# Routing tables with pairs of tiles innermost, 576-byte rows, reordered weight loads, and three smaller moves in a macaron MoE block on one core

**Trace summary.** How to read it: one execution, slowest core, us unless ns; L and a number is a source line. 1 busy time by engine, 2 the same in 40 slices (tenths; PEclk the granted TensorE clock), 3 DMA queues, 4 the chain that set the end, 5 groups by cost and what they waited for, 6 DMA issues and landing times.

```text
span 573.1 us, 13796 instructions
## 1 busy us (share of the span) xinstructions
PE 491.9 (86%) x4171; PEld 344.1 (60%) x4171; DVE 387.4 (68%) x1046; ACT 340.5 (59%) x765; POOL 293.1 (51%) x408
## 2 busy tenths in 40 slices
PE   8679999998788999999999999968078689779991
PEld 4348999983345555555555555535044358779991
DVE  6815777764686788988988888796036437857770
ACT  4115666641535688888888888945045466446650
POOL 9042444406897667676756457623710504554442
PEclk9977999998965799999999999998656979979997
DMA  8981222211000000000000000000100122223100
GB/s 220 232 237 34 62 67 66 54 38 37 12 21 21 7 11 13 7 11 13 12 7 2 3 4 2 3 2 20 52 15 2 39 53 63 62 61 92 47 31 0
DMA packets 28566, 24.88 MB, mean 43 GB/s; under 512 B 5651, under 2 KB 26042, under 8 KB 28240
## 3 DMA queue, kind: packets, MB, share of 16 engines
q1 hardware_dynamic: 23952, 15.52, 10.7%
q0 software_dynamic: 4544, 8.49, 5.4%
HBM read 14.65 MB, written 9.99 MB: 43 GB/s over the span
## 4 chain that ended last, share of the span: by engine, by line
PE 64%; DVE 12%; issue 7%; another core or an unknown queue 6%; ACT 5%; DMA 2%; POOL 1%; DVEq 1%; SPq 1%; ACTq 0%; POOLq 0%
PE PS L664 13%; PE PS L677 12%; PE PS L805 11%; PE PS L768 9%; PE PS L753 6%; DVE Smax L1453 5%; PE PS L738 3%; PE PS L790 3%; PE PS L835 2%; ACT QkT L892 2%; PE PS L654 1%; ACT Pt L993 1%; PE PS L815 1%; PE PS L823 1%
## 5 line engine op out<-in xcount | busy, mean ns | idle before, releaser
L1453 DVE TENSOR_REDUCE Smax<-PS 128x4 f32<-128x1024 f32 x128 | 156.2, 1223 | 68.4 <-PE PS L768 46.3
L993 ACT ACTIVATE Pt<-PS 128x1024 f32<-128x1024 f32 x128 | 128.5, 1033 | 21.2 <-remote 13.1
L664 PE MATMUL PS<-XsT,Ws 128*128 128x128 f32 x624 | 92.3, 293 | 4.1 <-issue 2.3
L768 PE MATMUL PS<-QkT 24*128 24x256 f32 x512 | 67.8, 344 | 27.2 <-issue 13.9
L677 PE MATMUL PS<-W,HsT 128*128 x624 | 86.0, 282 | 5.1 <-DVE Ys L1348 3.9
L933 ACT ACTIVATE HsT<-PS,Bs 128x128 f32<-128x128 f32 x156 | 48.7, 363 | 62.9 <-PE PS L664 59.7
L664 PEld LDWEIGHTS PS<-XsT,Ws 128*128 128x128 f32 x624 | 78.7, 198 | 9.2 <-ACT XsT L892 2.8
L768 PEld LDWEIGHTS PS<-QkT 24*128 24x128 f32 x512 | 43.1, 204 | 66.5 <-issue 30.0
L677 PEld LDWEIGHTS PS<-W,HsT 128*128 128x128 f32 x624 | 77.4, 195 | 8.1 <-issue 7.5
L805 PE MATMUL PS<-Pt,Vg 128*32 128x256 f32 x1024 | 78.4, 421 | 1.4 <-issue 0.9
L449 POOL DMA_INDIRECT Xs<-rows,TokI x39 | 39.1, 1002 | 62.2 <-DVE Ys L1348 28.8
(11 more groups left out here) (190 smaller groups left out, 719.5 us busy)
## 6 DMA issues: line engine op xcount, KB each, us to landing
AtCol<-slots SPq DMA_DIRECT2D x39, 65.5 KB, 1.8
mid<-Ys SPq DMA_DIRECT2D x39, 64.0 KB
rows<-XX SPq DMA_DIRECT2D x8, 260.0 KB, 9.6
XX<-x SPq DMA_DIRECT2D x8, 256.0 KB, 4.9
W<-w1T SPq DMA_DIRECT2D x1, 2048.0 KB, 8.2
W<-w2T SPq DMA_DIRECT2D x1, 2048.0 KB
QkT<-NmaxT SPq DMA_DIRECT2D x64, 4.0 KB
Xs<-rows,TokI POOLq DMA_INDIRECT x39
```

The costliest lines, as they stand in the source:

```text
L664: last = nc.tensor.matmul(PS[:, 2 + 2 * (n % 2) + c // 2, (c % 2) * P:(c % 2 + 1) * P], Ws[:, n % R_WS, c * P:(c + 1) * P], XsT[:, n % 2, ...
L768: last = nc.tensor.matmul(PS[:, max_bank(m, pair) + h % 2, tt * T:(tt + 1) * T], QkT[rows, m % R_QK, 0, tt * P:(tt + 1) * P], QkT[rows, m ...
L993: nc.scalar.activation(Pt[:, m % 2, 2 * pair:2 * pair + 2, :, :].rearrange("p h c t -> p (h c t)"), PS[:, score_bank(m, pair):score_bank(m ...
L1453: nc.vector.tensor_reduce(Smax[:, b % 2, :, at:at + 33:32].rearrange("p t h -> p h t"), PS[:, max_bank(m, pair):max_bank(m, pair) + 2, :]. ...
```

**Timings so far.**

- median of 3 runs: 576.37 us (575.4 to 576.39)
- profiled execution, its own time: 574.9 us
- its span, first to last instruction: 573.1 us
- mean granted TensorE clock: 0.902
- busy, share of the span: PE 86%, DVE 68%, PEld 60%, ACT 59%, POOL 51%
- experts(0): first to last tile (PE): 42.7 us to about 127 us
- chain that ended last, by engine: PE 64%, DVE 12%, issue 7%

**Computes.**

```python
def _L0_ffn_ref(x, Wr, br, W1, b1, W2, b2):
    xf = x.reshape(-1, D)                               # 4096 tokens x 128
    expert_idx = jnp.argmax(xf @ Wr.T + br, axis=-1)    # 8 experts, top 1
    h = jax.nn.relu(jnp.einsum('td,efd->etf', xf, W1) + b1[:, None, :])   # D_FF = 512
    y = jnp.einsum('etf,edf->etd', h, W2) + b2[:, None, :]
    out = y[expert_idx, jnp.arange(xf.shape[0])]
    return out.reshape(B, S, D)

x = x + 0.5 * _L0_ffn_ref(_layernorm(x), ...)    # first routing, first expert stage
x = x + _L0_attn_ref(_layernorm(x), ...)         # 16 sequences of 256 tokens, 16 heads of 8
x = x + 0.5 * _L0_ffn_ref(_layernorm(x), ...)    # second routing, second expert stage
```

**Patch.** The one-hot tables get a new layout. They were `[column or tile, token tile]` with the 32 token tiles innermost; they become `[pair of token tiles, column or tile, 2]`. The full-size constants that they were compared with (`ColAll`, `TileAll`, made by GpSimd in buffers shared with the attention) go away; the comparison broadcasts `Col` and `Tile`, which hold each number twice. `AtCol` is written in two halves, and `invert` begins its first 16 matmuls after the first half. A row of `XX` becomes 144 values (576 bytes) instead of 131, and a row of `rows` 144 instead of 130 (520 bytes). The SyncE queue now issues half of W1, the eight stores to `rows`, B2, the other half of W1, and W2 in two halves; the attention's small loads and one store to `slots` follow the store of the fourth tile of the first expert stage. DVE's halving of B2 waits for B2 alone. The second routing's lot 0 does its norm, logits, one-hot, pick and scan one step sooner. GpSimd executes one more DRAIN between placing lots 0 and 1 and the second expert stage's scatters.

```diff
+N_PAIR = N_TILES // 2
+ROW_STEP = P + 16
-POOL_NORM_AT = 42
-POOL_LOGITS_AT = 45
+POOL_NORM_AT = 41
+POOL_LOGITS_AT = 44
-INVERSE_AT = {44: 0, 57: 1}
+INVERSE_AT = {43: 0, 57: 1}
-HOT_AT = {47: 0, 57: 1}
-PICK_AT = {48: 0, 57: 1}
-SEEN_AT = {49: 0, 57: 1}
+HOT_AT = {46: 0, 57: 1}
+PICK_AT = {47: 0, 57: 1}
+SEEN_AT = {48: 0, 57: 1}
+LATE_LOADS = 3
...
-    rows = nc.dram_tensor("rows", [N_TILES * P, P + 2], F32).ap()
+    rows = nc.dram_tensor("rows", [N_TILES * P, ROW_STEP], F32).ap()
...
-        XX = sb("XX", [P, N_TILES, ROW])
+        XX = sb("XX", [P, N_TILES, ROW_STEP])
...
-        Col = sb("Col", [P, P], BF16)
+        Col = sb("Col", [P, P, 2], BF16)
+        Tile = sb("Tile", [P, S_TILES, 2], BF16)
-        AtCol = sb("AtCol", [P, P, N_TILES], BF16)
-        AtTile = sb("AtTile", [P, S_TILES, N_TILES], BF16)
-        Ids = sb("Ids", [P, 2, S_TILES, N_TILES], BF16)
+        AtCol = sb("AtCol", [P, N_PAIR, P, 2], BF16)
+        AtTile = sb("AtTile", [P, N_PAIR, S_TILES, 2], BF16)
+        Ids = sb("Ids", [P, N_PAIR, 2, S_TILES, 2], BF16)
...
-            sp.dma_start(W1[:], w1T).then_inc(w1_in, 16)
+            half = N_EXP * D_FF // 2
+            sp.dma_start(W1[:, 0:half], w1T[:, 0:half]).then_inc(w1_in, 16)
+            sp.wait_ge(const_done, N_CONST)
             sp.wait_ge(ln_shift, 1)
             for c in range(N_CHUNK):
                 a, b = c * CH, (c + 1) * CH
-                sp.dma_start(row_tiles[:, a:b, :], XX[:, a:b, 0:P + 2]).then_inc(rows_out[c], 16)
-            for dst, src in ((W2, w2T), (B2, b2.partition_broadcast(P))):
-                sp.dma_start(dst[:], src).then_inc(w2_in, 16)
-            (G8, Cos, Sin, Wqkv in two parts, Wp in 16 parts, slots<-Sent: loaded here)
+                sp.dma_start(row_tiles[:, a:b, :], XX[:, a:b, :]).then_inc(rows_out[c], 16)
+            sp.dma_start(B2[:], b2.partition_broadcast(P)).then_inc(b2_in, 16)
+            sp.dma_start(W1[:, half:], w1T[:, half:]).then_inc(w1_in, 16)
+            for a in (0, half):
+                sp.dma_start(W2[:, a:a + half], w2T[:, a:a + half]).then_inc(w2_in, 16)
+            def late_loads():
+                (the same 21 loads and the store slots<-Sent)
             for s in range(S_TILES):
                 sp.wait_ge(y_ready, s + 1)
                 sp.dma_start(mid[s * P:(s + 1) * P, :], Ys[:, s % R_YS, :]).then_inc(y_kept[s % R_YS], 16)
+                if s == LATE_LOADS:
+                    late_loads()
...
-            nc.gpsimd.iota(TileAll, [[1, S_TILES], [0, N_TILES]], ...)
-            nc.gpsimd.iota(ColAll, [[1, P], [0, N_TILES]], ...)
+            nc.gpsimd.iota(Tile[:], [[1, S_TILES], [0, 2]], ...)
+            nc.gpsimd.memset(XX[:, :, ROW:ROW_STEP], 0.0).then_inc(const_done, 1)
...
             for i in range(2):
                 for j in range(*ROUTE_LOTS[i]):
                     place(i, j)
+            nc.gpsimd.drain()
...
             def invert():
                 pe.wait_ge(ids_ready, 2)
-                pe.wait_ge(at_col, 1)
                 for j in range(N_TILES):
-                    last = nc.tensor.matmul(PS[:, 3, 0:2 * S_TILES], AtCol[:, :, j],
-                                            Ids[:, :, :, j].rearrange("p a t -> p (a t)"),
+                    if j % COL_TILES == 0:
+                        pe.wait_ge(at_col, j // COL_TILES + 1)
+                    last = nc.tensor.matmul(PS[:, 3, 0:2 * S_TILES], AtCol[:, j // 2, :, j % 2],
+                                            Ids[:, j // 2, :, :, j % 2].rearrange("p a t -> p (a t)"),
...
-                    act.wait_ge(w1_in, 16)
+                    act.wait_ge(w1_in, 16 * 2)
...
-                wide = [P, S_TILES, N_TILES]
-                tt_(AtTile[:], TileAll, DivF[:].unsqueeze(1).to_broadcast(wide), ALU.is_equal).then_inc(at_tile, 1)
+                wide = [P, N_PAIR, S_TILES, 2]
+                tt_(AtTile[:], Tile[:].unsqueeze(1).to_broadcast(wide), pairs(DivF[:]).to_broadcast(wide), ALU.is_equal).then_inc(at_tile, 1)
                 dve.wait_ge(at_tile, 1)
-                tt_(Ids[:, 0, :, :], AtTile[:], FromEnd[:].unsqueeze(1).to_broadcast(wide), ALU.mult).then_inc(ids_ready, 1)
-                tt_(AtCol[:], ColAll, ModF[:].unsqueeze(1).to_broadcast([P, P, N_TILES]), ALU.is_equal).then_inc(at_col, 1)
+                tt_(Ids[:, :, 0, :, :], AtTile[:], pairs(FromEnd[:]).to_broadcast(wide), ALU.mult).then_inc(ids_ready, 1)
+                half = [P, N_PAIR // 2, P, 2]
+                for b in (slice(0, N_PAIR // 2), slice(N_PAIR // 2, N_PAIR)):
+                    tt_(AtCol[:, b], Col[:].unsqueeze(1).to_broadcast(half),
+                        pairs(ModF[:])[:, b].to_broadcast(half), ALU.is_equal).then_inc(at_col, 1)
...
-                dve.wait_ge(w2_in, 16 * 2)
+                dve.wait_ge(b2_in, 16)
                 ts_(B2[:], B2[:], 0.5, None, ALU.mult).then_inc(b2_ready, 1)
```

More of the change, by code:

```diff
@@ L158, in program @@
         Xs = sb("Xs", [P, R_XS, ROW])
-        Xs2 = AtCol[:].rearrange("p d j -> p (d j)").bitcast(F32)[:, 0:R_X2 * ROW].rearrange("p (u r) -> p u r", r=ROW)
+        Xs2 = AtCol[:].rearrange("p b d i -> p (b d i)").bitcast(F32)[:, 0:R_X2 * ROW].rearrange("p (u r) -> p u r", r=ROW)
         Xr = sb("Xr", [P, 2, P])
@@ L175, in program @@
         Rr = sb("Rr", [P, 2, SEQ_TILES * 2 * N_HEAD])
-        RotRn = sb("RotRn", [P, 2, 2, 2, SEQ_TILES, P])
-        Rot = RotRn[:, 0]
-        ColAll = RotRn[:].rearrange("p a u q t d -> p (a u q t d)").bitcast(BF16).rearrange("p (c j) -> p c j", j=N_TILES)
+        Rot = sb("Rot", [P, 2, 2, SEQ_TILES, P])
         RotB = sb("RotB", [P, 2, SEQ_TILES, P])
-        Rn = RotRn[:, 1].rearrange("p u q t (h d) -> p u (q t h) d", d=HD)
+        Rn = sb("Rn", [P, 2, SEQ_TILES * 2 * N_HEAD, HD])
         Zero = sb("Zero", [P, HD])
@@ L186, in program @@
         YuT = sb("YuT", [P, N_GRP, T])
-        TileAll = YuT[:].rearrange("p g t -> p (g t)").bitcast(BF16)[:, 0:S_TILES * N_TILES].rearrange("p (t j) -> p t j", j=N_TILES)
         Rden = sb("Rden", [P, SEQ_TILES * N_HEAD // 2, 2])
@@ L200, in program @@
         w2_in = sem("w2_in")
+        b2_in = sem("b2_in")
         rope_in = sem("rope_in")
@@ L303, in program @@
         TURN_BANKS, LGT_BANKS, LG_BANKS = (0, 1, 4), (2, 3), (6, 5)
+        COL_TILES = N_TILES // 2
         HIGH, LOW = ((0, slice(0, 3, 2)), (1, slice(0, 2))), ((0, 1), (1, 2))
@@ L373, in _ @@
                 a, b = c * CH, (c + 1) * CH
-                sp.dma_start(row_tiles[:, a:b, :], XX[:, a:b, 0:P + 2]).then_inc(rows_out[c], 16)
-            for dst, src in ((W2, w2T), (B2, b2.partition_broadcast(P))):
-                sp.dma_start(dst[:], src).then_inc(w2_in, 16)
[L377 to L386, removed]
+                sp.dma_start(row_tiles[:, a:b, :], XX[:, a:b, :]).then_inc(rows_out[c], 16)
[4 more added lines that the diff above has]
+            def late_loads():
+                for dst, src in ((G8, g_rms.partition_broadcast(P)), (Cos, rope_cos), (Sin, rope_sin)):
+                    sp.dma_start(dst[:], src).then_inc(rope_in, 16)
+                sp.dma_start(Wqkv[:, 0:2 * P], wqkvT[:, 0:2 * P]).then_inc(rope_in, 16)
+                sp.dma_start(Wqkv[:, 2 * P + N_EXP:3 * P + N_EXP], wqkvT[:, 2 * P:3 * P]).then_inc(rope_in, 16)
+                for g in range(N_GRP):
+                    for h in range(GH):
+                        at = 2 * GH * HD * (g // 2) + 2 * HD * h + HD * (g % 2)
+                        sp.dma_start(Wp[at:at + HD, 0:P], wpT[HD * (GH * g + h):HD * (GH * g + h + 1), :]).then_inc(wp_in, 16)
+                sp.dma_start(slots[N_EXP * CAP:N_EXP * CAP + P, :], Sent[:]).then_inc(sent_out, 16)
             for s in range(S_TILES):
@@ L422, in _ @@
         def _(pool):
-            nc.gpsimd.iota(Col[:], [[1, P]], channel_multiplier=0, allow_small_or_imprecise_dtypes=True).then_inc(const_done, 1)
-            nc.gpsimd.iota(TileAll, [[1, S_TILES], [0, N_TILES]], channel_multiplier=0, allow_small_or_imprecise_dtypes=True).then_inc(const_done, 1)
-            nc.gpsimd.iota(ColAll, [[1, P], [0, N_TILES]], channel_multiplier=0, allow_small_or_imprecise_dtypes=True).then_inc(const_done, 1)
+            nc.gpsimd.iota(Col[:], [[1, P], [0, 2]], channel_multiplier=0, allow_small_or_imprecise_dtypes=True).then_inc(const_done, 1)
+            nc.gpsimd.iota(Tile[:], [[1, S_TILES], [0, 2]], channel_multiplier=0, allow_small_or_imprecise_dtypes=True).then_inc(const_done, 1)
+            nc.gpsimd.memset(XX[:, :, ROW:ROW_STEP], 0.0).then_inc(const_done, 1)
             nc.gpsimd.iota(FromEnd[:], [[-1, N_TILES]], base=N_TILES, channel_multiplier=0, allow_small_or_imprecise_dtypes=True).then_inc(const_done, 1)
@@ L464, in place @@
                     slots, bass.IndirectOffsetOnAxis(ap=SlotI[:, j:j + 1], axis=0),
-                    XX[:, j, :], None,
+                    XX[:, j, 0:ROW], None,
                     bounds_check=N_EXP * CAP - 1, oob_is_err=False).then_inc(lot_out[i], 16)
@@ L702, in fill_const @@
```

(17 more changed lines are left out.)

**Predicted.** TensorE was taken to set the pace from about 56 us to the first expert stage's end, leaving gains only ahead of the first expert tile: 5.5 us there, booked as 576.4 - 5.4 = 571.0 us, range 567.5 to 574.5.

**Effect.** The kernel after takes 557.29 us, the median of ten runs (552.88 to 563.94); the kernel before, in the runs made beside it, 575.49 us (571.16 to 576.83). By the medians that is 18.2 us less, where 5.4 us were forecast. The profiled execution after took 556.34 us with a span of 554.5 us, against 573.1 us before, and a mean granted clock of 0.909 against 0.902.

The account below looks back on a forecast made before the run.

Parts of the forecast that it names:

- the front: Ahead of the first expert tile: experts begin near 37 us instead of 42.7, a gain of 5.5 us.
- the store of 520-byte rows: Storing `rows`, about 19.5 to 29 us: 147 to 179 GB/s; 576-byte rows at 300 GB/s take about 8 us, not 13.
- the small loads: The attention's loads leave the stretch ahead of the experts, helping W2 arrive at 34 to 35 us; no separate size.
- the backlog in front of the gathers: DMA ahead of the experts: backlog nearly gone, first gather issued at about 33 us, landing in some 2.5 us.
- The token numbers: Ahead of the first gather: TensorE starts after half of `AtCol`, so they come 1 to 2 us sooner.
- The late loads: First expert stage: they hold the SyncE queue about 11 us, just covered by six output buffers; nothing large taken back.
- Lot 0's step and the DRAIN are off the path: Second routing's earlier lot 0 step and added GpSimd DRAIN: claimed off the path, no gain or loss booked.

**Why the prediction was wrong.**

The main cause of the measured 18.2 us is not one part but three, and the prediction had one of them. In the profiled executions 4.6 us come from the front (all that lies ahead of the first expert tile), 9.0 us from the attention (a part of these by chance) and 5.3 us from the end of the program. The last two it had put off the path, at nothing.

**The front: the size right, but two of its terms off.** The prediction said that the store of 520-byte rows fills the DMA engines at a low rate, that 576-byte rows would go at about 300 GB/s, and that the experts would begin near 37 us instead of 42.7 (5.7 us; it booked 5.5 and then 5.4). TensorE's first work on an expert tile began at 37.93 us instead of 42.71, and at 36.20 to 37.69 us in four more profiled runs with 576-byte rows. The stores landed after 4.1 us instead of 9.6 (medians). With 520-byte rows put back alone, the rate fell from 218 to 314 GB/s to 152 to 221, and the first up-projection, at 38.74 us in the kernel after and 37.02 to 38.53 us in the four others, moved to 41.11 us. With the small loads put back alone it stayed at 38.53 us, so these, which the prediction counted in, gave nothing that could be seen here. The two terms are these: the first gather was to be issued at about 33 us and to land in some 2.5 us, with W2 in at 34 to 35 us. It was issued at 31.04 us, but DVE read its rows 5.2 us behind the issue (4.4 to 4.6 us in the four other runs, 6.4 us before), and TensorE waited for W2 until 37.93 us. So the backlog in front of the gathers was not nearly gone. The two misses almost cancel: that the first tile came near 37 us is in part luck.

**The token numbers: right in kind, too small.** For TensorE to turn the tables into the token numbers TokI sooner, the prediction allowed 1 to 2 us. TokI was there 3.5 us sooner, since the 32 inversion matmuls out of the denser layout took 1.55 us in two pieces instead of 4.83 us. Not all of it counted: TensorE's last wait ahead of the experts was then for W2.

**The late loads: right.** The small loads that were moved behind the fourth tile's store were to hold the SyncE queue for about 11 us without harm. They held it from 53.3 to 62.1 us, and TensorE was busy for all of the 16 us from 50 to 66.

**"Lot 0's step and the DRAIN are off the path": this step failed, twice.**

The DRAIN. The program ends with a DRAIN on GpSimd, 10.17 us in the kernel before, behind everything else: the last Ys, DVE's output of the last expert tile, starts at 561.85 us of a span of 573.1. With the added DRAIN it takes 4.93 us; with that DRAIN taken out again and all else kept it took 10.17 us again; with it put into the kernel before, together with lot 0's earlier steps, it took 4.93 us there. The added one takes 14.36 us, from 437.3 to 451.7, but 6.3 us of these lie beside the last placing DMAs, and GpSimd's next work came only at 460.06 us. So "off the path" is true of the added instruction, and not of the one at the end that it shortens. The prediction had the span's last 11 us before it and did not read them: in the chain of waits that end was booked as 1.19 us on GpSimd's queue.

Lot 0's step. Lot 0 is the first group of token tiles in the second routing; DVE counts over its one-hot table in eight scans. At their old step GpSimd wrote HL (the attention's rotated q and k in a high and a low part) at the same time, and the scans took 3.68 us instead of 0.90, the longest of them 1321 ns beside a median of 188; DVE had its maxima to deliver behind them, and TensorE stood idle for 2.95 us, after which the granted clock was at 0.50 (1.2 GHz) from 386 to 390 us. With the scans alone put back to their old step they took 3.69 us, TensorE stood idle for 3.00 us, and the kernel took 561.85 us against 557.29 (medians; the single runs overlap). The stretch around the scans, between two transpositions of the attention's output, took 20.2 us then and 20.8 in the kernel before, against 16.8 to 17.7 in the five profiled runs with short scans, in none of which TensorE was idle there for 1 us. GpSimd's two instructions keep their 2.53 us, and the longest scan lasts about as long as one of them (1.28 us). The Trainium skill, "SBUF — State Buffer", section "SBUF: two separate sides", says that DVE and GpSimd share a pair of ports as an exclusive lock for a whole instruction, and that a DVE instruction with two SBUF inputs takes part in it against a GpSimd instruction that reads SBUF. The trace agrees: the scans have two SBUF inputs, HL's instructions read SBUF, and it is DVE that waits. In the change two instructions that make the one-hot table moved next to HL in turn (0.75 us instead of 0.31, and 0.73 instead of 0.31), but these are two and not eight.

**The sum.** About 5 us at the front (4.6 to 6.4 by the profiled runs), 3 to 4.6 us by the scans' step (the stretch around them, and the medians), 5.2 us by the DRAIN: some 13 to 15 of the 18.2 us. The rest lies in the attention behind the scans and is not settled. There both kernels stall while GpSimd writes lot 0 to its slots (TensorE idle for 13.0 us before and 11.0 after), the granted clock falls to 0.50, and how long it stays there differs: until after 437 us before, until about 421 us after. The scans do not decide this: with all of lot 0's steps put back, and so long scans, the stall was 13.5 us and the clock was 1.00 again from 421 us; with short scans but without the added DRAIN the stall was 12.1 us and the clock still 0.71 on average from 421 to 428 us. And the attention of kernels with short scans took from 316.2 to 323.2 us in three other profiled runs (325.7 us in a fourth that was long as a whole, 568.99 us), so the profiled pair's 9.0 us is partly chance; whether the medians' last 3 to 5 us are, too, can't be told from these runs. A range of 567.5 to 574.5 us left no room for any of this: two small moves were given nothing, and no row was read for either.

**What to carry to other kernels.**

Account for the span to its very end: the instruction that closes the program, here the last DRAIN on GpSimd, can end some 10 us behind the last computation, and a part of its time (5.2 us here) may be had earlier, where the engine idles. An instruction moved by one step is to be costed by what stands beside it on the other engine at the old and at the new place, and not by its own time alone (here 0.9 us, and 3.7 beside GpSimd). A forecast that comes out near can hold two misses that cancel: each term is to be compared with its own row. And where a transfer fills the DMA engines at half the rate of its neighbours (here 147 to 179 GB/s), its row width is worth a look.

**What the runs showed of the hardware that was not expected.**

- DRAIN on GpSimd in a program with 142 indirect DMAs: 10.17 us at the end where none had stood before it, 4.93 us where another had stood after 97 of them, with 45 to follow. More indirect DMAs since the last DRAIN went with a longer one, but not in proportion: counted from the end of the last indirect DMA's record on GpSimd, the DRAIN lasted 3.8 us after 45, 8.0 us after 97 (the added one) and 9.0 us after 142. The number alone was not varied, and what it waits for isn't shown. It is not the landing of the last output: the SyncE queue, which waits for all of that, reached its own DRAIN at 565.3 us in the kernel before, and GpSimd's ended at 572.9.
- Storing 4,096 rows from SBUF: rows of 520 bytes at 147 to 179 GB/s (152 to 221 with only the width put back), rows of 576 bytes at 218 to 314 GB/s, so that the wider rows, with 11% more bytes, were written sooner. Whether the width, the alignment in DRAM or the unbroken 2,304 bytes per partition on the SBUF side does it wasn't tried apart.
- The 32 matmuls with AtCol as their stationary operand: 4.83 us with its columns 64 bytes apart in SBUF, 1.55 us with them 4 bytes apart; their weight loads alone took 4.55 and 1.30 us. The step of the moving operand Ids went from 64 to 4 bytes as well, so that the two aren't told apart by the matmuls. The clock does not make the difference: in the kernel before 10 of these matmuls fell into the us from 29 to 30, at a granted clock of 1.00, and 9 into that from 31 to 32, at 0.50.
